# A vision block with routed experts: expert results added into the output rows by accumulating indirect transfers

## The diff under test

The iota for the destination now gives a token's row in the output, the same for both experts, and empty slots get rows beyond the output, which the bounds check drops. SyncE stores the attention rows of each image into the output during the attention. Each result transfer adds into the output's row in DRAM. Since the two rows of a token must not be in flight at once, the transfers of a tile wait for the landing of those of the tile before. y_d, the buffer yin and the third block are gone.

```diff
-                pool.iota(dsti[:, :], pattern=[[4 * HT, NT // 2], [2, 2]], base=1, channel_multiplier=4).then_inc(tables, 1)
-                pool.iota(padi[:, :, :], pattern=[[ST, NE + SPARE], [1, SQ]], base=2 * T, channel_multiplier=SQ)\
+                pool.iota(dsti[:, :], pattern=[[HT, NT]], base=0, channel_multiplier=1).then_inc(tables, 1)
+                pool.iota(padi[:, :, :], pattern=[[ST, NE + SPARE], [1, SQ]], base=T, channel_multiplier=SQ)\
...
+                def store_rows(b):
+
+                    sp.wait_ge(h2_done, b + 1)
+                    sp.dma_start(out_v[bass.ds(b, 1)].rearrange("a p t n -> (a p) t n"),
+                                 h2v[:, bass.ds(2 * b, 2), 0:D]).then_inc(o_out, 16)
...
                 with sp.Fori((GB + SPARE) // 2, B // 2) as i:
                     for s in range(2):
                         sp.wait_ge(g_ps, 2 * i + s - 1)
                         load_rows(2 * i + s, s)
+                        sp.sem_inc(begun, 1)
+                        store_rows(2 * i + s - 2)
+                for b in range(B - 2, B):
+                    store_rows(b)
...
-                    dve.scalar_tensor_tensor(out=ypr[:, s, :, 0], in0=sel[:, :], scalar=-1.0, in1=xin[:, s, :, W_DST],
-                                             op0=ALU.mult, op1=ALU.add).then_inc(ypr_done, 1)
+                    dve.tensor_copy(ypr[:, s, :, 0], xin[:, s, :, W_DST]).then_inc(ypr_done, 1)
...
-                def send(n, s):
+                def send(n, i, s):
+
+                    if s == 1:
+                        pool.wait_ge(ys_out[0], 64 * i + 64)
+                    elif not (isinstance(n, int) and n == 0):
+                        pool.wait_ge(ys_out[1], 64 * i)
                     pool.wait_ge(ydst_done, n + 1)
                     for q in range(SQ):
                         pool.wait_ge(ys_done, SQ * n + q + 1)
                         pool.sem_inc(sent, 1)
                         pool.indirect_dma_start(
-                            out=y_d[:, :], out_offset=bass.IndirectOffsetOnAxis(ap=ydst[:, s, q:q + 1], axis=0),
-                            in_=ys[:, s, q, :], in_offset=None).then_inc(ys_out[s], 16)
+                            out=out_rows[:, :], out_offset=bass.IndirectOffsetOnAxis(ap=ydst[:, s, q:q + 1], axis=0),
+                            in_=ys[:, s, q, :], in_offset=None, bounds_check=T - 1, oob_is_err=False,
+                            compute_op=ALU.add).then_inc(ys_out[s], 16)
+
+                pool.wait_ge(o_out, 16 * B)
...
-        y_v = y_d[0:2 * T, :].rearrange("(b p m) n -> b p (m n)", p=HT, m=4)
-        out_v = out.rearrange("b (h p) n -> (b h) p n", p=HT)
-        with nc.Block() as block:
-
-            @block.sync
...
```

More of the change, by code:

```diff
@@ L68 @@
 XROWS = NE * REG + SPARE * ST
-YROWS = 2 * T + (NE + SPARE) * ST
 ROWS = B * C * NP
@@ L95 @@
 FSL = 4
-YSL = 4
 GG = 4
@@ L113, in vit_block @@
         slots_d = nc.dram_tensor("slots_d", [XROWS, ROW], F32).ap()
-        y_d = nc.dram_tensor("y_d", [YROWS, D], F32).ap()
         h2 = sb("h2", [128, NT * GC])
@@ L241, in vit_block @@
         assert end <= gate_at
-        yin, end = carve(0, HT, [YSL, GG, 2, D])
-        assert end <= WORK
         p_kd = ctx.enter_context(nc.psum_tensor("p_kd", [128, 2, 512], F32))
@@ L346, in vit_block @@
         ys_out = sems("ys_out", 2)
-        yin_ld = sems("yin_ld", YSL)
-        sum0 = sem("sum0")
-        sum1 = sem("sum1")
         o_out = sem("o_out")
@@ L602, in vit_block @@
         SENT = 2 * (B - LATE - GB - PARTS) + 3 * LATE
+        out_v = out.rearrange("b (t p) n -> b p t n", p=HT)
+        out_rows = out.rearrange("b t n -> (b t) n")
         x_v = x.rearrange("b c (i k) w -> (b c i) (k w)", k=PATCH).rearrange("(t p) n -> t p n", p=128)
@@ L633, in _ @@
                     load_rows(s, s)
-                with sp.Fori(1, GB // 2) as i:
+                for b in range(2, 4):
+                    sp.wait_ge(g_ps, b - 1)
+                    load_rows(b, b % 2)
+                    store_rows(b - 2)
+                with sp.Fori(2, GB // 2) as i:
                     for s in range(2):
@@ L1854, in send @@
                         pool.indirect_dma_start(
-                            out=y_d[:, :], out_offset=bass.IndirectOffsetOnAxis(ap=ydst[:, s, q:q + 1], axis=0),
-                            in_=ys[:, s, q, :], in_offset=None).then_inc(ys_out[s], 16)
+                            out=out_rows[:, :], out_offset=bass.IndirectOffsetOnAxis(ap=ydst[:, s, q:q + 1], axis=0),
+                            in_=ys[:, s, q, :], in_offset=None, bounds_check=T - 1, oob_is_err=False,
+                            compute_op=ALU.add).then_inc(ys_out[s], 16)
+                pool.wait_ge(o_out, 16 * B)
                 whole = NT - GT - SENT
                 for n in range(EARLY):
-                    send(n, n % 2)
+                    send(n, n // 2, n % 2)
                     if n < whole:
@@ L1872, in _ @@
                     for s in range(2):
-                        send(2 * i + s, s)
+                        send(2 * i + s, i, s)
                 for s in range(2):
                     pool.wait_ge(ys_out[s], 64 * (ETILES // 2))
-        y_v = y_d[0:2 * T, :].rearrange("(b p m) n -> b p (m n)", p=HT, m=4)
-        out_v = out.rearrange("b (h p) n -> (b h) p n", p=HT)
-        with nc.Block() as block:
-            @block.sync
[L1883 to L1915, removed]
 _INS = ['x', 'L0_tok_channel_weights', 'L0_attn_W_qkv', 'L0_attn_W_proj', 'L0_attn_b_proj', 'L0_attn_proj_mat',
```

## What the kernel has to compute

```python
# h: (64, 196, 192)
h = einsum(pool(x), channel_weights)
h = h + attention(layernorm(h))
z = layernorm(h)
topk_scores, topk_idx = top_k(z @ Wg, 2)
p = softmax(topk_scores)
y_e = gelu(z @ W1[e] + b1[e]) @ W2[e] + b2[e]      # for each of 8 experts
out = h + sum over the two picked experts of p * y_e
```

## Where the time went without the edit

| | before |
|---|---|
| time, median of 3 runs (range) | 1603.72 us (1602.65 to 1607.13) |
| the profiled execution: its time, its span | 1603.72 us, 1602.0 us |
| busy TensorE, VectorE, ScalarE, GpSimd | 1155.7, 1145.3, 808.1, 652.0 us |
| first and last issue of a transfer to y_d | 1027.8 us, 1510.5 us |
| DMA share from 1130 to 1500 us, and from 1540 us to the end | 0.65, 0.91 |
| DMA packets on the software queue from 1130 to 1500 us, as a share of 16 engines | 13.9% |

### Its profile

How to read it: one execution, slowest core, us unless ns; L and a number is a source line. 1 busy time by engine, 2 the same in 40 slices (tenths; PEclk the granted TensorE clock), 3 DMA queues, 4 the chain that set the end, 5 groups by cost and what they waited for, 6 DMA issues and landing times. The chain is left out here.

```text
span 1602.0 us, 28090 instructions
## 1 busy us (share of the span) xinstructions
PE 1155.7 (72%) x7909; PEld 943.0 (59%) x7909; DVE 1145.3 (71%) x2540; ACT 808.1 (50%) x2225; POOL 652.0 (41%) x691
## 2 busy tenths in 40 slices
PE   0303243245789999999999996799999999999500
PEld 0203122133458777877778775688888888888400
DVE  5685988989766878778787884477565655656385
ACT  1433323343146666666666663466666666676300
POOL 6000000000123267777777776365676444444300
PEclk9999999999999999999999999799999999999855
DMA  9999999997000111111111111566777666666399
GB/s 379 426 425 381 401 404 422 370 425 272 3 1 2 53 64 40 41 39 39 42 39 41 38 41 41 153 200 190 239 230 210 188 189 179 188 175 184 121 345 334
DMA packets 150891, 302.45 MB, mean 189 GB/s; under 512 B 53105, under 2 KB 117027, under 8 KB 140067
## 3 DMA queue, kind: packets, MB, share of 16 engines
q1 hardware_dynamic: 100012, 244.46, 42.8%
q0 software_dynamic: 23280, 42.66, 8.0%
q10 hardware_dynamic: 27527, 14.48, 3.0%
HBM read 242.30 MB, written 58.88 MB: 188 GB/s over the span
## 5 line engine op out<-in xcount | busy, mean ns | idle before, releaser
L1854 POOL DMA_INDIRECT y_d<-work x224 | 217.4, 971 | 230.7 <-ACT work L1698 175.4
L1043 DVE TENSOR_REDUCE h<-h 128x14 f32<-128x3584 f32 x63 | 244.5, 3881 | 73.8 <-DMA h<-in_x_dram 73.8
L473 POOL DMA_INDIRECT slots_d<-h,work x256 | 251.8, 983 | 68.3 <-issue 64.5
L1666 PE MATMUL p_qt<-us,work 128*128 128x192 f32 x1344 | 231.8, 329 | 14.3 <-issue 14.3
L1666 PEld LDWEIGHTS p_qt<-us,work 128*128 128x128 f32 x1344 | 216.9, 190 | 27.8 <-issue 27.8
L848 ACT ACTIVATE h<-h 128x256 f32<-128x256 f32 x294 | 117.4, 400 | 228.9 <-DMA h<-in_x_dram 122.4
L780 POOL TENSOR_TENSOR work<-work 98x528 f32<-98x528 f32 x128 | 136.3, 1065 | 142.1 <-ACT work L950 77.6
L1771 DVE TENSOR_TENSOR xtr<-p_kd,xtr 128x512 fp32r<-128x512 f32 x112 | 71.7, 682 | 141.0 <-ACT xtr L1715 141.0
L1489 PE MATMUL p_qt<-kuw,work 128*98 128x104 f32 x1536 | 147.8, 253 | 1.2 <-ACT work L960 1.2
L1489 PEld LDWEIGHTS p_qt<-kuw,work 128*98 128x98 f32 x1536 | 145.7, 165 | 3.1 <-ACT kuw L933 1.3
L1705 ACT ACTIVATE work<-p_qk,work 128x512 f32<-128x512 f32 x56 | 38.6, 690 | 159.2 <-PE p_qk L1657 156.3
(11 more groups left out here) (289 smaller groups left out, 2847.9 us busy)
## 6 DMA issues: line engine op xcount, KB each, us to landing
h<-in_x_dram SPq DMA_DIRECT2D x84, 1792.0 KB, 13.1
work<-slots_d SPq DMA_DIRECT2D x56, 400.0 KB, 3.6
work<-y_d SPq DMA_DIRECT2D x64, 294.0 KB
us<-in_L_ffn_W_dram SPq DMA_DIRECT2D x56, 288.0 KB
us<-in_L_ffn_W_dram SPq DMA_DIRECT2D x56, 192.0 KB
us<-in_L_ffn_W_dram SPq DMA_DIRECT2D x112, 96.0 KB
out_dram<-h ACTq DMA_DIRECT2D x32, 294.0 KB
work<-in_L_ffn_b_dram SPq DMA_DIRECT2D x56, 96.0 KB
```

Source lines behind the costliest of these rows:

```text
L473: pool.indirect_dma_start(out=slots_d[:, :], out_offset=bass.IndirectOffsetOnAxis(ap=hbi[:, k, n:n + 1], axis=0), in_=h2v[:, n, :], in_off ...
L1043: dve.tensor_reduce(strips[:, r % RING, s, :], xt[:, s, :].rearrange("p (k j l) -> p j k l", k=PATCH, l=PATCH), AX.XY, ALU.add).then_inc(p ...
L1666: mm = pe.matmul(p_qt[:, q // 2, D * (q % 2):D * (q % 2) + D], hid[:, m, 128 * q:128 * q + 128], w2t[:, s, m, :], start=(m == 0), stop=(m ...
L1854: pool.indirect_dma_start(out=y_d[:, :], out_offset=bass.IndirectOffsetOnAxis(ap=ydst[:, s, q:q + 1], axis=0), in_=ys[:, s, q, :], in_offs ...
```

## On the chip

The edit cost 3.2% of the run time.

The kernel after the change took 1656.38 us (median of 4 runs, 1652.22 to 1660.33) against 1605.43 us before (1602.65 to 1608.65): a ratio of 1.0316, 95% interval 1.0282 to 1.035. It is slower by 51 us, where 60 us faster was forecast. The profiled execution took 1660.33 us, its span is 1657.7 us.

The account below looks back on a forecast made before the run. Prediction: TensorE's stream sets the loop at 8.70 us a tile, transfers bound the last block. Removing that block gives about 1517 us; 56 tiles x 0.5 us give back 28, so 1545 us, 8 times in 10 between 1512 and 1610.

Parts of the forecast that it names:

- The gain of the removed block: End of the kernel: the last block, 87.6 us on the path and bound by transfers, goes away.
- the floor of about 1517 us: Whole kernel: time without the last block, with 3 us more for the end, before any loss in the tile loop.
- The stores of attention rows: In the attention, where the DMA share is low: the 64 stores were given no cost.
- The form of the loop: Tile loop: with the wait, GpSimd's period is 0.3 + 4.75 + L, L being the landing; about 3.6 us of L are free.
- The start and the landing together: Tile loop: 0.3 us to start plus some 4.1 us for an accumulating landing, 0.5 us a tile too long.
- four transfers in 4.75 us: Tile loop: GpSimd's time to make a tile's four transfers, kept at 4.75 us for accumulating ones.
- the way to the other side: Tile loop: much slower accumulation, in descriptors or DMA engines, landings over 5.2 us, tile 10.5 us, about 1618 us; slower: 0.17.
- GpSimd's idle time from late tiles, 3.95 us: Tile loop: GpSimd idles 3.95 us a tile until ScalarE's weighting, and the wait puts the landing there.

Follow-up runs that it names:

- a held-back start: Plain transfers with the wait, and in the last 28 tiles two GpSimd fills between that wait and the first transfer, against the kernel at 1518.74 us: 1535.05 us.

## Review

### Why the prediction was wrong

**The main cause.** The wait for the tile before puts GpSimd's descriptor making and the landing of its transfers in series, and the add lengthens both. The making of four transfers went from 4.75 to 7.30 us. From there to the first transfer of the next tile it took 4.0 us in the tile measured and 3.7 us on average over 20 late tiles, where plain transfers that waited in the same way, with a fill ahead of each, took 2.4 us. The sum, 11.3 us in the tile measured and 10.98 us on average, exceeds the 8.70 us that TensorE needs. The kernel loses 1656.38 - 1517.16 = 139 us in the loop, and wins back only the 86 us of the removed block. With plain transfers and the same wait it took 1518.74 us, with adds that need no wait 1556.36 us, with both 1656.38 us. Plain transfers with both delays imitated by fills on GpSimd took 11.2 us for a late tile, and 1640.27 us in all. By the profiled executions, 83 us of the loss lie in the first 28 tiles and 58 us in the rest.

**What was right.** The gain of the removed block and the floor of about 1517 us: with plain transfers to separate rows and no wait the kernel took 1517.16 us. The stores of attention rows cost nothing that this floor shows. The form of the loop was right too: a tile is the start after the wait, plus the four transfers, plus the landing. The start and the landing together were put at 0.3 + 4.1 = 4.4 us; the chain and the timeline show 1.0 + 3.0 = 4.0 us, and 3.7 us on average.

**The step that failed.** The sum kept "four transfers in 4.75 us", read from plain transfers, as the term for adding ones. It measured 7.30 us, 2.55 more a tile. In the prediction's own sum, 0.3 + 4.75 + 4.1 = 9.15 us becomes 1.0 + 7.30 + 3.0 = 11.3 us. With 7.30 put in and nothing else changed, that sum gives 11.7 us a tile and 1517 + 56 x 3.0 = 1685 us, which is slower, as measured. Slower descriptors were named as the way to the other side, at a tile of 10.5 us and 1618 us, and given too little chance. The trace before held no adding transfer, so the term should have had a wide range of its own and not a single figure.

**A second miss, in the tiles that scatter.** The sum took GpSimd's idle time from late tiles, 3.95 us. In the first half GpSimd also sends two scatters a tile, about 1.3 us each from start to start, which leaves 1.4 us. Adding transfers overrun that without any wait: with adds to separate rows the first 28 tiles took 10.05 us each and a late one 8.68 us, 39 us in all; plain transfers with a fill of 0.6 us ahead of each cost 22 us in the same place. In the kernel after, the scatters run while the landing is awaited, and the first 28 tiles still took 11.7 us each against 10.8 later.

**My first explanation, too.** The longer making alone, in series with the wait, was expected to take about 1630 us. Plain transfers with the wait and a fill of 580 words ahead of each took 1555 and 1559 us in two runs and 1585 and 1588 us in two. That run imitated only 1.4 of the 2.5 us, so it neither shows that the making is most of the loss nor rules it out. An estimate from the tiles measured: plain transfers need 4.8 + 2.4 = 7.2 us, 1.5 us less than the 8.70; the making takes 2.5 us more, the landing and start 1.3 us more on average. The landing alone would then just fit, the making alone would overrun by about 1.0 us a tile, and both together overrun by 2.3 us, which is 10.98 less 8.70. What the runs do show is that the two add up in one slack: in the second half of the loop, fills ahead of each transfer cost 2 us in the run profiled, a held-back start 16 us, and both together 71 us.

**Why the wait stands, and the price of a landing.** The wait could not simply be dropped: a token's two experts add to one row. The Trainium skill, "DMA: Bandwidth & Descriptors", section "Rules for kernel authors", says that an accumulating DMA reads its destination and writes it later with nothing holding the bytes in between, and that one has to wait for the earlier DMA's semaphore. No run here had two adds to one row in flight, so none shows what would be lost. The Trainium skill, "DMA: Bandwidth & Descriptors", section "Anatomy of one DMA — SWDGE (gpsimd) path", fits a transfer as 2.0 us and its bytes over 436 GB/s, by which 128 rows of 768 bytes come to an estimate of 2.2 us. The chains here show 4.76 us for an adding one under the weight loads, from the start of its issue, of which 1.76 us is the making, and 2.56 us for a plain one in the run with both delays imitated. The measurement decides.

**What stays open.** Why an adding transfer takes GpSimd longer, and why it lands later. In the kernel after, the software queue's packets took 13.7% of the engines' time over the span in 44784 packets; before, and also with the add alone taken out, it was 8.0% in 23280. So the add brings more and smaller packets; whether these delay the landing no run varied. How the loss divides between the making and the landing is an estimate, as said. 17 of the 39 us of the add without the wait were not isolated; from 1030 to 1280 us VectorE waited 21.6 us there, in six waits, for the landing of the tile two before, and not at all with plain transfers. Why the tiles that scatter lose more than the later ones, once the wait is there, was not isolated either.

### What to carry to other kernels

A wait for a landing joins an engine's issue time and the transfers' latency into one loop, and the slack of that loop is spent once: add up issue, landing and restart against the period of the engine that sets the pace, before asking which of them is "free". When an operation changes kind (a plain transfer to an adding one), its old duration is no term for the new one, as 0.97 us was none for 1.54; measure it in a small kernel or give it a range. A wait that cost 1.6 us with plain transfers cost 100 us with adding ones and turned a gain of 86 us into a loss of 51, so test such parts both alone and together. When a delay is imitated by other work, check in the timeline that the work lies where the delay did, and read the stages of a loop apart before totals are compared.

### What the runs showed of the hardware

An indirect transfer of 128 rows of 768 bytes took GpSimd 0.96 to 0.97 us plain, without or with a bounds check, and 1.55 us in the median with an add in DRAM (1.54 at least, 1.60 on average, in the kernel after). Under the weight loads an adding one landed 3.0 us after its descriptors were made in the tile measured, at a DMA share of 0.64, and GpSimd started the next indirect transfer 1.0 us after the landing. A plain one landed 1.24 us after its descriptors were made in the run with both delays imitated, at a DMA share of 0.46, and a fill started 0.24 us after the landing.

Fills on GpSimd beside VectorE's tensor_scalar from SBUF to SBUF made one of the latter 789 ns instead of 374. The Trainium skill, "SBUF — State Buffer", section "Who interferes with whom", has VectorE's two-port modes and GpSimd block each other over a shared pair of ports, and names tensor_scalar among the instructions that can; this trace agrees, with the 415 ns a piece. An experiment that keeps one engine busy can slow another in this way, and the 9.30 us of the late tiles in that run hold some of it.
